# Layer one and its queries moved ahead of the loop, loads moved to SP, fewer rows gathered ahead

## The chip, the cores and the metric

One core of one Trainium2 chip runs the whole program. The metric is the device time of one execution in microseconds. The runs shown of the kernel before took 163.35, 163.71 and 167.54 us; their median is 163.71.

## The reference, cut to what matters

32 sequences (B) of 32 tokens (T) with 256 features (D), float32. Four layers follow each other, each added to its input:

```python
x = x + einsum('bct,bcd->bdt', x, W0[cond])                     # layer 0: mixes the 32 tokens of a sequence
x = x + x @ W1.T + ((x @ A1[id].T) @ B1[id].T) * s1[id]          # layer 1: dense plus a rank-16 adapter per sequence
q, k, v = x @ Wq.T, x @ Wk.T, x @ Wv.T                           # layer 2: 8 query heads, 4 key heads of 32
q, k = rope(rms(q)), rope(rms(k))                                # positions kv_lens[b] + t
k_blocks[blk, :, off], v_blocks[blk, :, off] = k, v              # the new rows go into a paged cache
p = softmax(where(allowed, q @ k_all.T / 16, -inf))              # a window of 128 keys behind each query
x = x + (p @ v_all) @ Wo.T
x = x + x @ W3[expert] + b3[expert]                              # layer 3: one of 16 experts per sequence
```

Sequences share the cache: a row that one sequence writes can lie in another one's window. So all new keys and values must be written before any sequence's 160 keys are read.

## The kernel before, in words

The five engines each run a list of instructions written out by hand in its order; semaphores tie them together. There is no planner. TensorE does the matmuls and transposes (`tr`), ScalarE (`act`) copies PSUM banks out and takes exponentials, VectorE (`dve`) does norms, masks and minima, GpSimd (`pool`) issues the indirect gathers and small products, and SP issues plain loads and writes.

**Ahead of the loop.** TensorE mixes (`mix_down`, L999) into x1T, the turned state after layer 0. `compose` (L1039) multiplies (I + W1) and B1 into the weights of K and V, so that `project_kv` (L1062) takes keys and values from x1T and xaT, the adapter's scaled low-rank state, without layer 1's result. The kernel before does the same for the queries: `compose(0, ...)` gives WqT and BQ, and `project_q` (L1074) takes three matmul terms per tile. Layer 1's own result x2T comes from `layer1(k)` (L1049), k from 0 to 3, and is first needed where VectorE adds it (L957); its four rounds stand in the loop, at X2_STEP.

**The cache.** Each sequence has a window of 11 blocks of 16 rows, and the 352 blocks are handled in three units of 128. `load_blocks(i)` (L429) gathers a unit's keys or values (i even or odd, 1 MB each); `permute(i)` (L581, ScalarE) reorders them into `window`; SP's `write_window(u)` (L342) writes 2 MB to `kv_rows` in HBM. SP also writes the new rows there (L357). Which 160 rows a sequence reads is found by `find_new_rows` (L1032) and four rounds of shift and select by the bits of the window's offset (L451 to L456, GpSimd), turned by `turn_rows` (L1087) into indices rowA and rowB.

**The loop.** It runs over n, one sequence per step, in groups g of four (B4). `gather_a(b)` (L477, issue at L483) brings 128 rows of sequence b into kvA(b), which has a place for every sequence; `gather_b(g)` brings the last 32 rows of four sequences at once. TensorE, in iteration n, does scores(n+1) (L1166), then `turn_ka(g)` (L1144) when n = 4g-3, `turn_kb(g)` when n = 4g-2, a turn of queries at Q_STEP, turn_probs(n-3), pv(n-4), and behind these the output projection (L1223, n-8) and layer 3 (L1236, n-9). `turn_ka(g)` waits for the rows of sequences 4g to 4g+3, one after the other. VectorE, in iteration n, takes the minimum of scores(n) with the mask (L947), then writes the inverse sum ri of sequence n-2 (L932, semaphore s_ri). ScalarE, in iteration n, takes exponentials of n, one distance row, and copies turned probabilities. GpSimd, in iteration n, waits for ri of n-2, forms the tail probabilities (L514), and then gathers:

```python
            nxt = FIRST
            for n in range(B + 2):
                ...
                    pool.wait_ge(s_ri, k + 1)                  # k = n - 2
                ...
                while nxt < min(B, n + AHEAD):
                    gather_a(nxt)
                    nxt += 1
```

SP loads experts behind the third write of a window; layer 3 waits for them.

Of the kernel before, what the change touches and what calls it, by code (L numbers as in the profile page):

```python
# [33 lines left out]
P = 128  # L34
B, T, D = 32, 32, 256
KC = D // P
# [31 lines left out]
AHEAD = 10  # L68
FIRST = 8
X2_STEP = (1, 3, 6)  # L70
LAST_UNIT = (3, 4)
# [51 lines left out]
def program(nc, x, cond, adapter_idx, table, kv_lens, expert_ids, W0, W1, A1, B1, s1, Wq, Wk, Wv, Wo, q_norm, k_norm,  # L123
# [10 lines left out]
    with ctx:  # L134
# [5 lines left out]
        def C(name, parts=P, a=0, b=None):  # L140
# [12 lines left out]
        BKV, BQ = natA, sb("BQ", [P, D])  # L153
# [94 lines left out]
                   flat(kvn[:, :, :]), flat(We_own[:, :, :, :].rearrange("p e c o -> p e (c o)"))]  # L248
# [66 lines left out]
        Q_BANK, Q_STEP = (5, 6, 1, 1), (2, 10, 14)  # L315
# [8 lines left out]

        @block.sync
        def _(sp):
# [11 lines left out]
            sp.dma_start(nat[:, :, 1, :], Wq.rearrange("(c p) d -> p c d", p=P)).then_inc(s_qw, 16)  # L338


# [21 lines left out]
            write_window(2, 4)  # L362
# [29 lines left out]
        def _(pool):  # L392
# [42 lines left out]
            for i in range(4):  # L435
                load_blocks(i)
# [12 lines left out]
            pool.wait_ge(s_rowf, 1)  # L449
            a, w = 1, WROWS  # L450
            for k in (3, 2, 1, 0):  # L451
                w -= 1 << k
                link(ptt(rows[:, 2, 0:w], rows[:, a, (1 << k):(1 << k) + w], rows[:, a, 0:w], ALU.subtract))  # L453
                link(pool.tensor_scalar(rows[:, 2, 0:w], rows[:, 2, 0:w], bits[0:B, k:k + 1], None, ALU.mult))
                link(ptt(rows[:, 1 - a, 0:w], rows[:, 2, 0:w], rows[:, a, 0:w], ALU.add))
                a = 1 - a  # L456
            assert a == 1
            pool.sem_inc(s_rowf, 1)

# [17 lines left out]
            def gather_a(b):  # L477
                if b == B // 4:
                    pool.wait_ge(s_perm[3], 1)
                if b == B // 2:  # L480
                    pool.wait_ge(s_winw[2], 64)
# [11 lines left out]
            for i in (4, 5):  # L493
                load_blocks(i)
# [26 lines left out]
        def _(act):  # L521
            act.dma_start(cst[:, cols.early:], consts[:, cols.early:]).then_inc(s_cst, 16)
            act.wait_ge(s_x, 32)
            act.dma_start(natA[:, :], A1.rearrange("n r d -> (n r) d")).then_inc(s_ab, 16)
            for oc in range(KC):
                act.dma_start(natB[:, oc, :].rearrange("p (n r) -> p n r", r=RANK),
                              B1[:, oc * P:(oc + 1) * P, :].rearrange("n o r -> o n r")).then_inc(s_bb, 16)
            act.dma_start(adp_i[:, :], adapter_idx.partition_broadcast(P)).then_inc(s_adp, 16)
            act.dma_start(scal[:, :], s1.unsqueeze(1).broadcast_to([ADAPTERS, RANK])).then_inc(s_adp, 16)
            for j, w in enumerate((q_norm, k_norm)):  # L530
                act.dma_start(ns[:, j, 0, :], w.partition_broadcast(P)).then_inc(s_norms, 16)
            act.dma_start(ids_i[:, :], expert_ids.unsqueeze(0)).then_inc(s_ids, 16)
            act.dma_start(nat[:, :, 3, :], Wo.rearrange("(c p) d -> p c d", p=P)).then_inc(s_wo_l, 16)
# [40 lines left out]
            for u in range(4):  # L574
                n = P if u < NU else NWI
                act.wait_ge(s_diag, u + 1)
                act.activation(diag[0:n, u, 0:n], C("ident", n, 0, n), ACT.Copy, scale=tab[0:n, u:u + 1]).then_inc(s_diag, 1)
            keep(4, WkvT[:, :, :], square(1))
            keep(4, BKV[:, :], bank[3][:, 0:D])

# [52 lines left out]
            def keep_x2(k):  # L633
                act.wait_ge(s_l1, k + 1)
                act.copy(x2T[:, k % 2, 512 * (k // 2):512 * (k // 2) + 512], bank[(0, 7)[k % 2]][:, :]).then_inc(s_x2, 1)
# [23 lines left out]
            keep(8, WoT[:, :, :], bank[3][:, :].rearrange("p (c o) -> p c o", c=2))  # L659
            root_q(2)  # L660
            keep_q(0)
            keep_qn(3)
            root_q(3)
# [33 lines left out]
            for n in range(B + TURN_TAIL):  # L697
# [38 lines left out]
        def _(dve):  # L736
# [162 lines left out]
            scale_down(0)  # L899
            dve.wait_ge(s_cnt, 1)  # L900
            step(stt(wr[0:NWI, 1, :], bank[7][0:NWI, 448:448 + BLOCK], 0.0, wr[0:NWI, 2, :], ALU.is_equal, ALU.mult))
            tt(wr[0:NWI, 3, :], wr[0:NWI, 1, :], wr[0:NWI, 0, :], ALU.mult).then_inc(s_val, 1)
            dve.wait_ge(s_tr, 1)
            rotations(1)
            scale_down(1)
# [3 lines left out]
            dve.wait_ge(s_nrow, 1)  # L909
            step(stt(rows[:, 0, :], bank[7][0:B, 0:WROWS], 0.0, C("win_row", B), ALU.is_equal, ALU.mult))  # L910
            tt(rows[:, 1, :], rows[:, 0, :], bank[7][0:B, 0:WROWS], ALU.add).then_inc(s_rowf, 1)  # L911

            for part in (BY_ROOT, COS, SIN, ADD):
                k_part[0][part]()
            for part in (SUMS, BY_ROOT, COS, SIN, ADD):
                k_part[1][part]()
            dve.wait_ge(s_rowT, 1)
            ts(rowA[:, :], bank[7][:, 200:200 + B], 1.0, None, ALU.subtract).then_inc(s_rowi, 1)
            for q in range(B4):
                ts(rowB[T * q:T * q + T, :], bank[7][0:KB, 240:240 + B].rearrange("p (n b) -> p n b", b=B4)[:, :, q],  # L920
                   1.0, None, ALU.subtract).then_inc(s_rowi, 1)
            masks(0)
# [62 lines left out]
        def _(pe):  # L985
# [63 lines left out]
            def layer1(k):  # L1049
                oc, h = k % 2, k // 2  # L1050
                if k == 0:
                    pe.wait_ge(s_wtA, 10)
                if k < 2:
                    pe.wait_ge(s_qk, NT)
                else:
                    pe.wait_ge(s_x2, k - 1)
                o = bank[(0, 7)[k % 2]]
                for kc in range(KC):
                    mm(o[:, :], W1T[:, kc, oc * P:(oc + 1) * P], x1T[:, kc, 512 * h:512 * h + 512], start=(kc == 0), stop=False)  # L1059
                mm(o[:, :], BT[:, oc * P:(oc + 1) * P], xaT[:, 512 * h:512 * h + 512], start=False, stop=True).then_inc(s_l1, 1)  # L1060
# [13 lines left out]
            def project_q(i):  # L1074

                if i == 0:
                    pe.wait_ge(s_wtA, 8)
                if i == 3:
                    pe.wait_ge(s_rowi, 5)
                for t in (2 * i, 2 * i + 1):  # L1080
                    o = bank[(5, 6, 0, 7)[i]][:, (t % 2) * D:(t % 2) * D + D]
                    for kc in range(KC):
                        mm(o, x1T[:, kc, t * P:(t + 1) * P], WqT[:, kc, :, :].rearrange("p s c -> p (s c)"), start=(kc == 0), stop=False)  # L1083
                    i_ = mm(o, xaT[:, t * P:(t + 1) * P], BQ[:, :], start=False, stop=True)
                i_.then_inc(s_qp, 1)
# [14 lines left out]
            turn_square(2, nat, 1, [(s_qw, 16)])  # L1100
            pe.wait_ge(s_w1i, KC)
# [3 lines left out]
            broadcast_blocks()  # L1105
            down(0)
            count_overwrites()
# [3 lines left out]
            find_new_rows()  # L1111
            project_kv(0, 1)
            project_kv(1, 0)
            project_kv(1, 1)
            compose(0, 5, lambda oc: WqT[:, oc, :, :].rearrange("p s c -> p (s c)"))
            turn_rows()
            project_q(0)
            project_q(1)
            pe.wait_ge(s_kvk, 4)
            pe.wait_ge(s_vk, 2)  # L1120
            turn_square(1, nat, 0, [])
            for oc in range(KC):
                i_ = tr(bank[2][:, oc * P:(oc + 1) * P], natB[:, oc, :], ident)
            i_.then_inc(s_wt, 1)
            pe.wait_ge(s_wop, KC)
            for s in range(GS):
                for oc in range(KC):
                    c0 = s * D + oc * P
                    i_ = tr(bank[3][:, c0:c0 + P],
                            wo_s[:, oc, s * KV:(s + 1) * KV], ident)  # L1130
            i_.then_inc(s_wt, 1)
            def turn_ka(g):
# [3 lines left out]
                else:  # L1136
                    pe.wait_ge(s_wtA, 11)
# [50 lines left out]
            def pv(n):  # L1188
# [25 lines left out]
            def project(g):  # L1214
# [4 lines left out]
                else:  # L1219
                    pe.wait_ge(s_x2, 4)  # L1220
# [86 lines left out]
```

## Time and profile before

| What | us |
|---|---|
| median of the runs shown | 163.71 |
| the profiled execution's own time | 164.17 |
| its span | 162.5 |
| busy: TensorE, VectorE, ScalarE, GpSimd | 129.9, 100.0, 94.7, 82.1 |

The profiled execution stands 0.46 us above the median. What lies around its span is 1.67 us. The page cuts the span into 40 slices of 4.06 us; a digit is the busy share in tenths (9 is 90% or more), and PEclk is the granted clock of TensorE in tenths of full speed:

```profile
PE   0020889999989981998948997899999999999972
ACT  0004556969363486267599377395977877767110
PEclk9999999999999997589975899999999999999999
DMA  3992995091369434950235977778878776565741
```

The slices from the 16th to the 23rd (65 to 93 us) are the first eight sequences of the loop. A busy time is an average over stages with different limits, so the sections below go by stretches and by single instructions. Starts and durations are in us.

### The profile page before, as it was taken

How to read it: one execution, taken by the hardware profiler on the slowest of the kernel's cores; microseconds unless marked ns; L12 is line 12 of the kernel's file. 1: busy time of each engine (PE TensorE's matmuls, PEld its weight loads, DVE VectorE, ACT ScalarE, POOL GpSimd, SP SyncE). 2: the span in 40 equal slices, each digit the busy share in tenths (PEclk: the TensorE clock that was granted, in tenths of full speed). 3: DMA queues.
4: the chain of work that ended last, by engine and by line, in shares of the span. 5: the costliest groups of instructions: out<-in, count | busy, mean ns of one | idle time of the engine just before them, and what ended most of it. 6: DMA issues, size and time to landing. Idle time of an engine off the chain costs nothing.

```text
span 162.5 us, 4249 instructions
## 1 busy us (share of the span) xinstructions
PE 129.9 (80%) x1414; PEld 90.3 (56%) x1414; DVE 100.0 (62%) x376; ACT 94.7 (58%) x288; POOL 82.1 (51%) x121
## 2 busy tenths in 40 slices
PE   0020889999989981998948997899999999999972
PEld 0010878599968860434424464475665757665651
DVE  0767830479851911528566278568879888988421
ACT  0004556969363486267599377395977877767110
POOL 2667800008847777803957057838778771314100
PEclk9999999999999997589975899999999999999999
DMA  3992995091369434950235977778878776565741
GB/s 91 319 236 61 388 421 240 4 444 73 120 267 385 147 111 105 375 206 2 69 97 195 388 209 221 242 237 232 232 198 233 231 214 177 158 162 167 188 137 34
DMA packets 21727, 32.57 MB, mean 200 GB/s; under 512 B 5162, under 2 KB 18730, under 8 KB 20682
## 3 DMA queue, kind: packets, MB, share of 16 engines
q1 hardware_dynamic: 15536, 19.76, 38.0%
q0 software_dynamic: 2960, 11.67, 21.5%
q10 hardware_dynamic: 3210, 0.87, 2.3%
q8 instruction: 11, 0.18, 0.5%
q14 instruction: 10, 0.08, 0.2%
HBM read 23.91 MB, written 8.39 MB: 199 GB/s over the span
## 4 chain that ended last, share of the span: by engine, by line
PE 62%; DMA 8%; DVE 8%; issue 8%; ACT 7%; SPq 6%; DVEq 0%
PE bank L1166 6%; PE bank L1236 5%; PE bank L1223 5%; PE bank L1059 5%; PE bank L1070 5%; PE bank L1083 4%; DMA kvn<-in_L_cond_weights,cond_i 4%; PE bank L1008 4%; PE bank L1182 4%; PE bank L1199 3%; PE bank L1231 3%; DMA We<-in_L_cond_W 3%; ACT blkp L590 2%; PE bank L1043 2%; DVE pr L936 2%
## 5 line engine op out<-in xcount | busy, mean ns | idle before, releaser
L706 ACT ACTIVATE pr<-S,nb 128x160 f32<-128x160 f32 x64 | 27.1, 430 | 5.7 <-DVE nb L947 5.7
L947 DVE CUSTOM_DVE_ANT_0 S<-bank,mask 128x160 f32<-128x160 f32 x64 | 18.0, 317 | 15.6 <-PE bank L1166 15.1
L936 DVE TENSOR_SCALAR pr<-pr,ri 128x128 f32<-128x128 f32 x64 | 25.6, 439 | 1.1
L514 POOL TENSOR_TENSOR prB<-pr,ri 128x64 f32<-128x64 f32 x32 | 9.7, 304 | 29.0 <-DVE ri L932 28.7
L483 POOL DMA_INDIRECT blkp<-kv_rows,rowA x16 | 16.5, 1029 | 7.1 <-DMA kv_rows<-blkp 4.8
L1166 PE MATMUL bank<-KT,QT 32*64 32x160 f32 x256 | 18.5, 335 | 1.9 <-issue 1.0
L483 POOL DMA_INDIRECT kvA<-kv_rows,rowA x16 | 16.4, 1023 | 6.4 <-issue 3.4
L693 ACT COPY PTA<-bank 128x256 f32<-128x256 f32 x32 | 11.8, 369 | 5.2 <-PE bank L1182 5.2
L1182 PE MATMUL bank<-cst,pr 128*128 128x128 f32 x64 | 13.4, 291 | 0.8 <-DVE pr L936 0.3
L1166 PEld LDWEIGHTS bank<-KT,QT 32*64 32x64 f32 x256 | 7.8, 136 | 9.4 <-issue 5.6
L706 ACT ACTIVATION_READ_ACCUMULATOR pr<-S,nb 128x1 f32 x64 | 12.6, 196 | 0.0
L453 POOL TENSOR_TENSOR rows<-rows 32x168 f32<-32x168 f32 (+3 forms) x4 | 2.5, 637 | 16.7 <-DVE rows L911 16.5
L1059 PE MATMUL bank<-x1T,W1T 128*128 128x512 f32 x16 | 10.9, 818 | 0.0
L1008 PE MATMUL bank<-mix,xin 128*128 128x128 f32 x32 | 6.4, 392 | 5.3 <-issue 5.3
L1182 PEld LDWEIGHTS bank<-cst,pr 128*128 128x128 f32 x64 | 7.3, 143 | 5.8 <-issue 5.1
L996 PE MATMUL bank<-cst,nat 128*128 128x128 f32 x12 | 2.3, 324 | 10.3 <-DMA nat<-in_L_cond_Wv 10.3
L544 ACT ACTIVATE nat<-cst,hi 128x160 f32<-128x160 f32 x24 | 10.4, 433 | 0.0
L1070 PE MATMUL bank<-WkvT,x1T 128*128 128x128 f32 x64 | 9.9, 277 | 0.0
L1223 PE MATMUL bank<-oT,WoT 128*128 128x128 f32 x64 | 9.3, 288 | 0.5 <-DVE oT L965 0.5
L535 ACT ACT_TABLE_LOAD x1 | 1.3, 1283 | 14.3 <-issue 14.3
L1008 PEld LDWEIGHTS bank<-mix,xin 128*128 128x128 f32 x32 | 6.2, 304 | 5.7 <-issue 5.7
L1083 PE MATMUL bank<-WqT,x1T 128*128 128x256 f32 x32 | 8.3, 382 | 0.6 <-ACT BQ L539 0.6
(206 smaller groups left out, 307.7 us busy)
## 6 DMA issues: line engine op xcount, KB each, us to landing
We<-in_L_cond_W SPq DMA_DIRECT2D x16, 256.0 KB
kvn<-in_L_cond_W SPq DMA_DIRECT2D x16, 256.0 KB, 3.6
kv_rows<-blkp SPq DMA_DIRECT2D x1, 2048.0 KB, 6.5
kv_rows<-blk SPq DMA_DIRECT2D x1, 2048.0 KB, 7.4
kv_rows<-blkp SPq DMA_DIRECT2D x4, 512.0 KB, 4.5
xin<-in_x SPq DMA_DIRECT2D x2, 512.0 KB, 5.5
kv_rows<-kvn SPq DMA_DIRECT2D x2, 512.0 KB, 2.8
be<-in_L_cond_b SPq DMA_DIRECT2D x32, 32.0 KB
```

The lines of the kernel that those rows point to most:

```text
L483: pool.indirect_dma_start(out=kvA(b, slice(0, 2 * KV)), out_offset=None, in_=written(b), in_offset=bass.IndirectOffsetOnAxis(ap=rowA[:, b: ...
L693: act.copy(dst, bank[5 + seq % 2][:, 0:2 * P].rearrange("p (u r) -> p u r", u=2)).then_inc(s_pts, 1)
L706: act.activation(pr[:, n // B4 % 2, u, n % B4, :], S[:, n % 2, u, :], ACT.Exp, bias=nb[:, n % 4, u:u + 1], scale=-1.0, accum_out=rs[:, n % ...
L936: ts(e_, e_, ri[:, n % 8, u:u + 1], None, ALU.mult).then_inc(s_pn, 1)
L947: dve.tensor_tensor_reduce(S[:, n % 2, u, :], bank[2 + (2 * n + u) % 3][:, 0:KEYS], mask[:, n, :], -SCALE, 3e38, ALU.add, ALU.min, nb[:, n ...
L1008: i_ = mm(bank[(5, 6, 4, 0)[2 * h + c]][:, t * P:(t + 1) * P], xin[:, 4 * h + t, c * P:(c + 1) * P], mix[:, 4 * h + t, :], start=True, sto ...
L1059: mm(o[:, :], W1T[:, kc, oc * P:(oc + 1) * P], x1T[:, kc, 512 * h:512 * h + 512], start=(kc == 0), stop=False)
L1070: mm(o, x1T[:, kc, tile], WkvT[:, kc, w], start=(kc == 0), stop=False)
L1083: mm(o, x1T[:, kc, t * P:(t + 1) * P], WqT[:, kc, :, :].rearrange("p s c -> p (s c)"), start=(kc == 0), stop=False)
L1166: i_ = mm(bank[2 + i % 3][GS * T * k:GS * T * k + GS * T, 0:KEYS], QT[h, g, j, :], KT[h, g % 2, j, :], start=True, stop=True)
L1182: i_ = tr(bank[5 + seq % 2][:, u * P:(u + 1) * P], src, ident)
L1223: i_ = mm(bank[7][:, oc * P:(oc + 1) * P], WoT[:, s, oc * P:(oc + 1) * P], oT[:, g % 2, :, s, :], start=(s == 0), stop=(s == GS - 1))
```

## The change

What it does, in seven edits:

- **Loads**: ScalarE issues only the late constants. A1, B1, the adapter's indices and scalings, the norms, the experts' indices and Wo go on SP's queue, behind x, Wk and Wv.
- **Layer 1 ahead**: `layer1` writes bank k; all four rounds and their copies (`keep_x2`) stand ahead of the loop. W1 and B1 are turned earlier. X2_STEP is gone.
- **Queries from x2T**: `project_q` takes two terms from x2T with plain WqT. compose(0, ...), BQ and their copies are gone.
- **Rows**: the shift and select moves from GpSimd to VectorE, as two instructions a round instead of three, ahead of the rotations and K's norm. rowA and rowB are made ahead of the second half of K's norm.
- **Third unit**: all six block loads go in one row; the fifth lands in QT. permute(4) and (5) stand ahead of the loop on ScalarE, after WoT and ahead of keep_qn(2). LAST_UNIT is gone, and the third window is written in one piece instead of four.
- **Gathers**: FIRST goes from 8 to 4 and AHEAD from 10 to 6.
- **Order**: diagonals and broadcasts earlier, turns of queries at n = 11 and 15 instead of 10 and 14, and changed places of permutes and distances.

The diff, cut to its core:

```diff
-AHEAD = 10
-FIRST = 8
-X2_STEP = (1, 3, 6)
-LAST_UNIT = (3, 4)
+AHEAD = 6
+FIRST = 4
...
-                   flat(kvn[:, :, :]), flat(We_own[:, :, :, :].rearrange("p e c o -> p e (c o)"))]
+                   flat(QT[:, :, :, :].rearrange("p n b c -> p n (b c)")), flat(We_own[:, :, :, :].rearrange("p e c o -> p e (c o)"))]
...
-        Q_BANK, Q_STEP = (5, 6, 1, 1), (2, 10, 14)
+        Q_BANK, Q_STEP = (5, 6, 1, 1), (2, 11, 15)
...
             sp.dma_start(nat[:, 1, 2, :], Wv).then_inc(s_kvw, 16)
+            sp.dma_start(natA[:, :], A1.rearrange("n r d -> (n r) d")).then_inc(s_ab, 16)
+            sp.dma_start(nat[:, :, 1, :], Wq.rearrange("(c p) d -> p c d", p=P)).then_inc(s_qw, 16)
             sp.dma_start(nat[:, :, 0, :], W1.rearrange("(c p) d -> p c d", p=P)).then_inc(s_w1, 16)
...
+            sp.dma_start(nat[:, :, 3, :], Wo.rearrange("(c p) d -> p c d", p=P)).then_inc(s_wo_l, 16)
...
-            write_window(2, 4)
+            write_window(2, 1)
...
-            for i in range(4):
+            for i in range(6):
                 load_blocks(i)
...
-            pool.wait_ge(s_rowf, 1)
-            a, w = 1, WROWS
-            for k in (3, 2, 1, 0):
...
             for b in range(FIRST):
                 gather_a(b)
-            for i in (4, 5):
-                load_blocks(i)
...
             keep_k(0)
...
             root_k(0)
+            keep_k(1)
             permute(2)
-            keep_k(1)
+            root_k(1)
+            keep_v(0)
             for j in (1, 2, 3):
                 distance(0, j)
-            root_k(1)
-            keep_v(0)
             keep_v(1)
+            keep_x2(0)
+            keep_x2(1)
             permute(3)
-            keep(5, WqT[:, :, :, :].rearrange("p k s c -> p k (s c)"), square(0))
-            keep(5, BQ[:, :], bank[5][:, 0:D])
             keep_qn(0)
             root_q(0)
             keep_qn(1)
-            keep(6, W1T[:, :, :], square(1))
-            keep(7, BT[:, :], bank[2][:, 0:D])
+            keep_x2(2)
             root_q(1)
+            keep_x2(3)
+            keep(7, WoT[:, :, :], bank[4][:, :].rearrange("p (c o) -> p c o", c=2))
+            permute(4)
+            permute(5)
             keep_qn(2)
...
+            scale_down(1)
+            a, w = 1, WROWS
+            for k in (3, 2, 1, 0):
+                w -= 1 << k
+                step(tt(rows[:, 2, 0:w], rows[:, a, (1 << k):(1 << k) + w], rows[:, a, 0:w], ALU.subtract))
+                step(stt(rows[:, 1 - a, 0:w], rows[:, 2, 0:w], bits[0:B, k:k + 1], rows[:, a, 0:w], ALU.mult, ALU.add))
+                a = 1 - a
...
-                i_ = mm(o, xaT[:, t * P:(t + 1) * P], BQ[:, :], start=False, stop=True)
+                        i_ = mm(o, x2T[:, kc, t * P:(t + 1) * P], WqT[:, kc, :, :].rearrange("p s c -> p (s c)"),
+                                start=(kc == 0), stop=(kc == KC - 1))
...
+            layer1(0)
+            layer1(1)
             project_q(0)
             project_q(1)
+            layer1(2)
+            layer1(3)
```

## Rows read from the trace of the kernel before

**Rows 1.** Busy time by stretch: start:end, us, each engine, clock, DMA share, GB/s.
```profile
core 0: us, PE busy (x) PEld busy (x) DVE busy (x) ACT busy (x) POOL busy (x), PEclk, DMA share, GB/s
118.90:127.79 8.89, 8.70 (x144) 5.68 (x141) 7.69 (x34) 7.10 (x29) 7.12 (x10) 1.00 0.77 211
...
136.69:162.50 25.81, 21.50 (x363) 14.24 (x359) 15.36 (x63) 10.47 (x41) 4.63 (x11) 0.99 0.50 144
```

**Rows 2.** Timeline of TensorE, turn_ka and pv: start, us, what, idle before.
```profile
74.72 0.49 PE L1144 MATMUL bank<-cst,kvA 128*128 128x128 f32 x3
...
83.72 0.44 PE L1199 MATMUL bank<-PTA,kvA 128*32 128x64 f32 x8 [2.05 <-ACT PTA L693]
84.84 1.12 PE L1144 MATMUL bank<-cst,kvA 128*128 128x128 f32 x4
97.60 0.66 PE L1144 MATMUL bank<-cst,kvA 128*128 128x128 f32 x4
109.39 0.66 PE L1144 MATMUL bank<-cst,blkp 128*128 128x128 f32 x4
118.90 0.66 PE L1144 MATMUL bank<-cst,blkp 128*128 128x128 f32 x4
```

**Rows 3.** Timeline of all engines behind scores(18).
```profile
118.47 0.50 PE L1166 MATMUL bank<-KT,QT 32*64 32x160 f32 x8
118.58 0.42 DVE L957 TENSOR_TENSOR x3T<-bank,x2T 128x256 f32<-128x256 f32 x1 [0.47 <-PE bank L1223]
120.53 0.16 DVE L932 RECIPROCAL ri<-rs 128x2 f32<-128x2 f32 x1
120.77 0.29 POOL L514 TENSOR_TENSOR prB<-pr,ri 128x64 f32<-128x64 f32 x1 [0.18 <-DVE ri L932]
121.21 1.00 POOL L483 DMA_INDIRECT blkp<-kv_rows,rowA  x1
```

**Rows 4.** Gathers of L483: landing at 121 to 131, then 49 to 62 us.
```profile
DMA to landing us min/median/max: 3.5/3.9/4.2
DMA to landing us min/median/max: 2.7/3.2/6.5
```

**Rows 5.** TensorE by stretch: start:end, us, busy, granted clock, DMA share, GB/s.
```profile
60.00:61.00 1.00, 0.32 (x3) 1.00 0.44 115
...
63.00:64.00 1.00, 0.00 (x0) 0.56 0.39 111
...
69.00:70.00 1.00, 1.00 (x2) 0.52 1.03 434
...
83.00:84.00 1.00, 0.28 (x8) 0.80 0.11 41
...
90.00:91.00 1.00, 1.00 (x3) 0.78 1.06 418
```

**Rows 6.** The chain of work that ended last: start, us, what.
```profile
48.85 0.43 PE bank L1084 x2
...
64.99 0.81 PE bank L1166 x8
65.80 3.71 PE bank L1059 x4
...
72.11 1.91 PE bank L1059 x4
74.02 0.87 PE bank L1060 x2
```

**Rows 7.** Timelines of ScalarE, VectorE and TensorE where the mixing starts.
```profile
14.28 1.28 ACT L535 ACT_TABLE_LOAD   x1 [14.28 <-issue]
15.79 1.72 ACT L561 COPY mix<-xaT 32x128 f32<-32x128 f32 x4
...
12.15 1.16 DVE L832 COPY mix<-xaT 32x128 f32<-32x128 f32 x4
...
16.73 6.40 PE L1008 MATMUL bank<-mix,xin 128*128 128x128 f32 x32 [5.34 <-issue]
```

**Rows 8.** Timelines of ScalarE and GpSimd: a permute, the first gather.
```profile
44.70 1.90 ACT L590 COPY blk<-kvA 128x2048 f32<-128x2048 f32 x1
...
49.32 1.06 POOL L483 DMA_INDIRECT kvA<-kv_rows,rowA  x1 [2.62 <-DMA kv_rows<-kvn]
```

More of the change, by code:

```diff
@@ L323, in program, with load_x @@
         out_rows = out.rearrange("b t d -> (b t) d").rearrange("(n p) d -> n p d", p=P)
+        def load_x(engine, j):
+            engine.dma_start(xin[:, 4 * j:4 * j + 4, :],
+                             x.rearrange("b c t -> (b c) t").rearrange("(n p) t -> p n t", p=P)[:, 4 * j:4 * j + 4, :]) \
+                .then_inc(s_x, 16)
         @block.sync
@@ L568, in _ @@
                 act.copy(tab[0:n, u:u + 1], tab_i[0:n, u:u + 1]).then_inc(s_diag, 1)
+            for u in range(4):
+                n = P if u < NU else NWI
+                act.wait_ge(s_diag, u + 1)
+                act.activation(diag[0:n, u, 0:n], C("ident", n, 0, n), ACT.Copy, scale=tab[0:n, u:u + 1]).then_inc(s_diag, 1)
+            keep_x1(1)
             keep(2, AT[:, :, :], bank[3][:, 0:D].rearrange("p (c o) -> p c o", c=KC))
@@ L573, in _ @@
                          bank[2][:, kc * D:(kc + 1) * D].rearrange("p (g s d) -> p s g d", g=G, s=GS)).then_inc(s_wtA, 1)
[L574 to L577, printed above, removed]
             keep(4, WkvT[:, :, :], square(1))
             keep(4, BKV[:, :], bank[3][:, 0:D])
+            keep(5, W1T[:, :, :], square(2))
+            keep(6, BT[:, :], bank[0][:, 0:D])
             def permute(i):
@@ L634, in keep_x2 @@
                 act.wait_ge(s_l1, k + 1)
[L635 removed]
+                act.copy(x2T[:, k % 2, 512 * (k // 2):512 * (k // 2) + 512], bank[k][:, :]).then_inc(s_x2, 1)
             keep_k(0)
@@ L654, in _ @@
             keep_qn(1)
-            keep(6, W1T[:, :, :], square(1))
-            keep(7, BT[:, :], bank[2][:, 0:D])
+            keep_x2(2)
             root_q(1)
+            keep_x2(3)
+            keep(7, WoT[:, :, :], bank[4][:, :].rearrange("p (c o) -> p c o", c=2))
+            permute(4)
+            permute(5)
             keep_qn(2)
-            keep(8, WoT[:, :, :], bank[3][:, :].rearrange("p (c o) -> p c o", c=2))
+            keep_qn(3)
             root_q(2)
+            root_q(3)
             keep_q(0)
-            keep_qn(3)
-            root_q(3)
             act.activation(warm[:, 1:2], eps[:, 0:1], ACT.Exp)
@@ L902, in _ @@
             tt(wr[0:NWI, 3, :], wr[0:NWI, 1, :], wr[0:NWI, 0, :], ALU.mult).then_inc(s_val, 1)
+            scale_down(0)
+            dve.wait_ge(s_nrow, 1)
+            step(stt(rows[:, 0, :], bank[7][0:B, 0:WROWS], 0.0, C("win_row", B), ALU.is_equal, ALU.mult))
+            step(tt(rows[:, 1, :], rows[:, 0, :], bank[7][0:B, 0:WROWS], ALU.add))
+            scale_down(1)
[5 more added lines that the diff above has]
+                a = 1 - a
+            assert a == 1
+            dve.sem_inc(s_rowf, 1)
             dve.wait_ge(s_tr, 1)
             rotations(1)
-            scale_down(1)
             rotations(0)
@@ L921, in _ @@
                    1.0, None, ALU.subtract).then_inc(s_rowi, 1)
+            for part in (SUMS, BY_ROOT, COS, SIN, ADD):
+                k_part[1][part]()
             masks(0)
@@ L1050, in layer1 @@
                 oc, h = k % 2, k // 2
[L1051 to L1057, printed above, removed]
+                if k == 3:
+                    pe.wait_ge(s_vk, 1)
+                elif k:
+                    pe.wait_ge(s_kvk, 2 * k)
                 for kc in range(KC):
-                    mm(o[:, :], W1T[:, kc, oc * P:(oc + 1) * P], x1T[:, kc, 512 * h:512 * h + 512], start=(kc == 0), stop=False)
-                mm(o[:, :], BT[:, oc * P:(oc + 1) * P], xaT[:, 512 * h:512 * h + 512], start=False, stop=True).then_inc(s_l1, 1)
+                    mm(bank[k][:, :], W1T[:, kc, oc * P:(oc + 1) * P], x1T[:, kc, 512 * h:512 * h + 512], start=(kc == 0), stop=False)
+                mm(bank[k][:, :], BT[:, oc * P:(oc + 1) * P], xaT[:, 512 * h:512 * h + 512], start=False, stop=True).then_inc(s_l1, 1)
             def project_kv(v, i):
@@ L1104, in _ @@
             compose(1, 3, lambda oc: WkvT[:, oc, :])
-            broadcast_blocks()
+            count_overwrites()
             down(0)
-            count_overwrites()
+            turn_square(2, nat, 0, [(s_wtA, 4)])
+            for oc in range(KC):
+                i_ = tr(bank[0][:, oc * P:(oc + 1) * P], natB[:, oc, :], ident)
+            i_.then_inc(s_wt, 1)
+            find_new_rows()
             down(1)
```

83 lines of the change are left out of this document (24 added, 59 removed).

## The prediction

> **What bounds the kernel now.** I read the work per stretch first, then the timelines of TensorE, VectorE and GpSimd around one group of four sequences, then the granted clock. In the last two thirds TensorE is the bound: a group takes 8.89 us and TensorE is busy 8.70 of them; the 25.81 us from the last group's key turning to the end hang on it too [rows 1]. The mark I count by is turn_ka(g), the first thing in each group that needs gathered rows. It starts at 74.72, 84.84, 97.60, 109.39 and 118.90 for g = 1 to 5 [rows 2], then at 127.79 and 136.69, where the stretches of rows 1 end and begin: spacings of 10.1, 12.8, 11.8, 9.5, 8.9 and 8.9. So the first groups hold some 9 us above the later pace; that is where the change aims, since layer one (four rounds between the scores) and two of the permutes sit there.
>
> **The step that decides: AHEAD 10 to 6.** GpSimd, in its iteration n, first waits for the inverse sums of sequence n-2 (s_ri), forms prB, and then gathers up to sequence n+AHEAD-1. TensorE runs turn_ka(g) in its iteration 4g-3, right after scores(4g-2), and it needs the rows of sequence 4g+3. Before, those were gathered in GpSimd's iteration 4g-6. Now they are gathered in iteration 4g-2, behind ri(4g-4), and VectorE writes that only after it has read scores(4g-2). So the last gather of a group can't start before TensorE has issued the scores directly ahead of the wait, and nothing else on TensorE lies between: the engine stands still for the whole trip.
>
> The trip's length is in the trace. With T the start of scores(18) at 118.47, VectorE adds x3 at 118.58, and after a softmax multiply, a mask and two minima gives ri(16) at 120.53; GpSimd's prB(16) follows at 120.77 and its next gather at 121.21, which is T+2.74 [rows 3]. That slot today fetches sequence 27; it will fetch 23, which turn_ka(5) wants. Landing takes 3.9 us in the median here (3.5 to 4.2), 3.2 around 50 us [rows 4]. So the rows are there at T+6.6 where turn_ka starts at T+0.43 today (118.90): **a stall of 6.2 us**. A second way gives the same: gather 27 lands today at 121.21+3.9 = 125.1, and turn_ka(6) starts at 127.79, so 2.7 us are to spare; four iterations later is 8.9 us later, and 6.2 are missing.
> The Trainium skill (DMA: Bandwidth & Descriptors, Anatomy of one DMA — SWDGE (gpsimd) path) fits 2.0 us plus bytes over 436e3; for 128 KB that is an estimate of 2.3 us, and each stall would be 1.6 us shorter, the time some 11 us lower. The trace's duration is used.
>
> **Clock after the stall.** TensorE's granted clock fell twice. Its last work before the first fall ends at 60.3, and the means of the stretches (0.56 in 63 to 64, 0.52 in 69 to 70) put half clock (1.2 GHz) from 63.1 to 70.0; the second time an idle stretch of 2.05 us ends at 83.72 [rows 2], and 0.80 and 0.78 put half clock from 83.6 to 90.4 [rows 5]: 6.8 us each time. Four layer-one matmuls take 3.71 us in the first stretch and 1.91 after it [rows 6]. A stall of 6.2 us is longer than either idle stretch before a fall (2.8 and 2.05). If the clock falls 2.8 us into it, 3.4 us of work come at half speed and half of them are lost; if at its end, 6.8. I take 1.9 us per stall, near the first; the ends are 0 and 3.2.
> Against it stands one place: TensorE is idle for 5.34 us before 16.73 [rows 7], and the page's slices show no lower clock there. The Trainium skill (TensorE: Matmul & The Clock Gate, HAM oscillation — how this bites in real kernels) tells of a loop with a wait for a DMA per tile that starts cold every time; by that each group pays. By the row alone none would.
>
> **Ahead of the loop, a gain.** ScalarE issues its loads until 14.28, loads a table and copies its mix quarters from 15.79, though VectorE had the turned matrix and copied its own quarters at 12.15; mix_down starts at 16.73, 0.94 behind ScalarE's first copy [rows 7]. With the loads on SP that copy starts at 12.15 and mix_down at 13.1: 3.6 us earlier. SP's own queue grows by nine small loads, but behind x, Wk and Wv; adp, scal and the norms may come a little later, for angles and masks that VectorE needs only 6 us on. Bounds 0 to 3.6; I take 3.6.
>
> TensorE from 13.1: mixing 6.4, turns and broadcasts 1.4, composing for K and V 2.8, down twice 3.6, turning W1 and B1 0.7, new rows 1.5: 29.7. Four projections of 2.68 and the row turn: 40.7. (These pieces are the chain's, one after the other from 16.73 to 44.18, less the waits.) Gone are the composition for the queries, 2.6, and the BQ matmuls, 0.43 for each of 8 tiles, 3.4. New here are four rounds of layer one at 1.91+0.87 = 2.8 each, 11.1 [rows 6]: 46.3 after two; x2 kept 46.9; queries 0 and 1 to 50.4; two more rounds to 55.9.
>
> The row selection is eight instructions on VectorE, 0.35 each like its two of 32x176 today, 2.8 in place of GpSimd's 9.9, but now stands ahead of the rotations and K's norms. Those start at about 33.2 and end at 44.5 for 45.6 today; the new rows land some 3.6 later, so the first gather, which waited 2.62 us for them, goes at 48.2 for 49.32 [rows 8]. A gain of 1.1, with no one waiting for it.
>
> **Then it is lost on ScalarE.** permute(4) and (5), 1.90 each [rows 8], now stand ahead of keep_qn(2). Keeping x2 ends at 56.5, WoT 57.0, the permutes 60.8, both query copies with squares 63.0, root 63.9, keep_q 64.5, the exponential's table 65.9, KT and its tail 67.3: scores(0) at 67.6 for 64.99 [rows 6] (durations as ScalarE has them today: 0.5 a copy or square of 512, 1.5 for the table with its first use). **+2.6** (bounds 0 and +4.5), with layer one done.
>
> **The loop, mark by mark.** turn_ka(1) needs gather 7, behind prB(0). From scores(0): S, root and cosines 3.1, S(1), masks, sines and halves 2.6, S(2) and ri 0.7, to the gather 0.6, landing 3.9: 10.9 in all; today 9.7. It starts at 78.5, **+3.8**.
> turn_ka(2): three steps at the pace of ScalarE (two exponentials 0.83, distance 0.33, copies 0.5: 1.7 a step), the trip 6.6: 11.7 to 12.3 for 10.1; **+1.9**.
> turn_ka(3): TensorE's work without layer three, 8.46-1.66 = 6.8, and the trip less 0.3, since three of the four turnings are done while the fourth waits, 6.3: 13.1 for 12.8, with the clock 15.0; **+2.2**.
> turn_ka(4): 8.46+6.3 = 14.8, with the clock 16.7, for 11.8; **+4.9**. turn_ka(5): for 9.5, **+7.2**. turn_ka(6) and (7): for 8.9, **+7.8** each. From there on no gather is left; only the clock costs, **+1.9**.
> Sum: 3.8+1.9+2.2+4.9+7.2+7.8+7.8+1.9 = **+37.5**. The profiled execution took 164.17, so 201.7; the median of the runs shown is 0.46 lower: **201**.
>
> Edits at nothing: turn_q at 11 and 15 removes waits of 0.4 for keep_kb, under the stalls. Window two in one write and the experts behind it, which SP issues from 86 on today, now come from about 61; both are hidden, and the 4.8 us that gather 16 waited for it fall away under the same trip. Uncover them and they are worth up to some 6 us, which the spacings above 8.9 already hold.
>
> **Rivals.**
> - The stalls come, the clock stays up: 37.5 less 6 times 1.9 is 26.1, 190. For it speaks 16.73. Chance 0.2.
> - The trip is much shorter, because ri comes early when VectorE isn't held by x3 (2.7 us landings, S and ri in 1.2): about 4 us a stall, 170 to 183. The x3 add waits for the projection that ends at T, so I give it 0.06.
> - **Faster**: the lookahead doesn't bind and the gain ahead of it shows. This decides once the last gather of a group lands before TensorE is at turn_ka, that is if the rows above are read an iteration wrong by three or more. Then turn_ka(1) comes at about 71, six groups of 8.9 and the 25.8 behind give a span of 150, with some 3 us of fill about 154 as time. Everything else in the change speaks for it (layer one out of the loop, experts early). Chance 0.09.
> - No change: a short stall cancels that gain. 0.04.
>
> **Chances.** The forecast (195 to 209) 0.61, no clock 0.2, short trip 0.06, same 0.04, faster 0.09. What a measurement of this kernel can tell from no change is about 2%. Range 183 to 209: the first two with their bounds (landing 3.2 to 4.2, clock 0 to 3.2). Faster 0.09, same 0.04, slower 0.87.
>
> **What would show it.** Right: idle of about 6 us before the fourth transpose of each turn_ka for g = 2 to 7, ended by the gather's DMA; GpSimd's gather(4g+3) after scores(4g-2); clock at half behind each; spacings of 15 to 17; mix_down at about 13; first scores near 67.6. Wrong: spacings near 9 with no wait on kvA; scores(0) far from 67; or gathers that go out while TensorE is still an iteration back.

## The result and the profile after

**20.7% slower.** The changed kernel takes 196.76 us (median of 10 runs, 195.65 to 198.87) for 163.53 (161.78 to 168.03): ratio 1.2067, 95% interval 1.2011 to 1.2123. The profiled execution took 196.57, its span is 194.8. Here and below, medians and ranges are over all runs, the ratios go by each kernel's fast runs alone (a run over 1.5% above the fastest is counted as slow), and the traces of experiments 2 and 3 are of slow runs.

The page of the kernel after: TensorE and its clock in 40 slices, and the two groups of turn_ka (the line is now L1139), with busy us and mean ns, then idle us ahead of them and what ended it.

```profile
PE   0039999998995260774954983992992795699983
PEclk9999999999999755555695798597599589589999
...
L1139 PE MATMUL bank<-cst,blkp 128*128 128x128 f32 x16 | 6.4, 400 | 16.7 <-DMA blkp<-kv_rows,rowA 16.7
...
L1139 PE MATMUL bank<-cst,kvA 128*128 128x128 f32 x16 | 5.4, 395 | 14.0 <-DMA kvA<-kv_rows,rowA 14.0
```

From slice 16 on there is a hole per group in TensorE's row, and in or behind it a dip in its clock. Turn_ka, which waited for no gather in the kernel before, now waits 16.7+14.0 = 30.7 us for gathers, in all seven groups from g = 1 on. The loss is 33.2.

The same by stretch, for the stretches between two fourth transposes of turn_ka (g = 3 to 7) and from the last to the end:

```profile
core 0: us, PE busy (x) PEld busy (x) DVE busy (x) ACT busy (x) POOL busy (x), PEclk, DMA share, GB/s
105.42:120.80 15.38, 11.25 (x144) 6.88 (x144) 7.19 (x34) 7.31 (x29) 7.09 (x11) 0.83 0.42 129
120.80:136.88 16.08, 12.27 (x143) 7.37 (x144) 6.47 (x32) 7.52 (x29) 7.18 (x11) 0.71 0.42 124
136.88:152.03 15.15, 10.52 (x139) 6.35 (x140) 6.63 (x32) 6.81 (x27) 7.68 (x11) 0.84 0.46 139
152.03:167.85 15.82, 11.66 (x139) 6.88 (x139) 6.56 (x32) 6.55 (x26) 7.00 (x10) 0.72 0.42 123
167.85:194.80 26.95, 22.72 (x356) 14.74 (x356) 12.40 (x51) 10.22 (x39) 3.19 (x9) 0.93 0.40 112
```

Against [rows 1]: a group of the same 139 to 144 matmuls takes 15 to 16 us for 8.89. VectorE, ScalarE and GpSimd are busy for as long within 0.6 us, or for less; the DMA share fell from 0.77 to between 0.42 and 0.46, which speaks against contention for bandwidth (experiment 1 settles that). TensorE is busy for longer (10.5 to 12.3 us for 8.70) because its clock is lower, and idle for 3.8 to 4.6 on top. The last stretch, where no gather is left, costs 1.1 more.

One trip in the trace, TensorE alone from scores(18), then the other engines in the same time:

```profile
131.36 0.50 PE L1161 MATMUL bank<-KT,QT 32*64 32x160 f32 x8
131.79 0.33 PE L1139 MATMUL bank<-cst,blkp 128*128 128x128 f32 x1
133.88 0.48 PE L1139 MATMUL bank<-cst,blkp 128*128 128x128 f32 x1 [1.76 <-DMA blkp<-kv_rows,rowA]
136.13 0.47 PE L1139 MATMUL bank<-cst,blkp 128*128 128x128 f32 x1 [1.77 <-DMA blkp<-kv_rows,rowA]
136.88 0.47 PE L1139 MATMUL bank<-cst,blkp 128*128 128x128 f32 x1 [0.28 <-DMA blkp<-kv_rows,rowA]
...
133.43 0.16 DVE L926 RECIPROCAL ri<-rs 128x2 f32<-128x2 f32 x1
...
133.66 0.29 POOL L510 TENSOR_TENSOR prB<-pr,ri 128x64 f32<-128x64 f32 x1 [0.19 <-DVE ri L926]
...
134.10 0.99 POOL L481 DMA_INDIRECT blkp<-kv_rows,rowA  x1
```

This is the chain of [rows 3], with turn_ka at its end: scores at T = 131.36, ri at T+2.07, prB at T+2.30, the gather at T+2.74, its rows turned (the fourth transpose) at T+5.52. A landing is here and below the time from a gather's issue until its rows are there. Only the row index in the gather is another than before. The rows of the group come one by one, so the wait is spread over the second, third and fourth transposes. The longest single wait is in the first group, g = 1, where gather 7 is now the one that stands behind the first ri:

```profile
77.77 0.48 PE L1139 MATMUL bank<-cst,kvA 128*128 128x128 f32 x1 [5.37 <-DMA kvA<-kv_rows,rowA]
```

### The profile page after: what moved, and what is told of

Read it like the earlier page. It is cut to its first block, busy times and chain, and to the rows that moved or that the text cites. A ratio compares the mean times of both kernels' runs of the same rounds, so it can differ in the third digit from the quotient of the medians.

```text
span 194.8 us, 4184 instructions
## 1 busy us (share of the span) xinstructions
PE 138.1 (71%) x1386; PEld 90.9 (47%) x1386; DVE 98.0 (50%) x384; ACT 93.6 (48%) x286; POOL 71.9 (37%) x109
## 3 DMA queue, kind: packets, MB, share of 16 engines
q1 hardware_dynamic: 18170, 20.34, 33.2%
## 4 chain that ended last, share of the span: by engine, by line
PE 38%; DMA 18%; issue 16%; DVE 13%; POOL 12%; ACT 1%; POOLq 0%; DVEq 0%
PE bank L1229 6%; DMA blkp<-kv_rows,rowA 6%; PE bank L1177 5%; POOL kvA L481 5%; PE bank L1161 4%; POOL blkp L481 4%; PE bank L1224 4%; DMA kvn<-in_L_cond_weights,cond_i 4%; PE bank L1194 4%; PE bank L1002 3%; DMA kvA<-kv_rows,rowA 3%; POOL prB L510 3%; DMA kvB<-kv_rows,rowB 2%; PE bank L1205 2%; PE bank L1010 2%
## 5 line engine op out<-in xcount | busy, mean ns | idle before, releaser
L663 ACT COPY KT<-bank 128x512 f32<-128x512 f32 x8 | 4.7, 584 | 39.8 <-PE bank L1139 39.8
L976 DVE TENSOR_TENSOR nat<-bank,be 128x256 f32<-128x256 f32 x8 | 3.4, 423 | 38.4 <-PE bank L1229 38.4
L1161 PE MATMUL bank<-KT,QT 32*64 32x160 f32 x256 | 20.9, 382 | 1.6 <-DVE nb L941 1.2
L930 DVE TENSOR_SCALAR pr<-pr,ri 128x128 f32<-128x128 f32 x64 | 20.3, 357 | 1.1
L1139 PE MATMUL bank<-cst,blkp 128*128 128x128 f32 x16 | 6.4, 400 | 16.7 <-DMA blkp<-kv_rows,rowA 16.7
L1177 PE MATMUL bank<-cst,pr 128*128 128x128 f32 x64 | 16.1, 342 | 0.2
L1139 PE MATMUL bank<-cst,kvA 128*128 128x128 f32 x16 | 5.4, 395 | 14.0 <-DMA kvA<-kv_rows,rowA 14.0
L684 ACT COPY PTA<-bank 128x256 f32<-128x256 f32 x32 | 11.8, 369 | 5.7 <-PE bank L1177 5.7
L1139 PEld LDWEIGHTS bank<-cst,blkp 128*128 128x128 f32 x16 | 2.6, 160 | 20.4 <-DMA blkp<-kv_rows,rowA 17.6
L1177 PEld LDWEIGHTS bank<-cst,pr 128*128 128x128 f32 x64 | 9.1, 170 | 4.6 <-issue 3.2
L1139 PEld LDWEIGHTS bank<-cst,kvA 128*128 128x128 f32 x16 | 2.5, 169 | 17.2 <-DMA kvA<-kv_rows,rowA 16.0
```

The source lines that it names most:

```text
L684: act.copy(dst, bank[5 + seq % 2][:, 0:2 * P].rearrange("p (u r) -> p u r", u=2)).then_inc(s_pts, 1)
L930: ts(e_, e_, ri[:, n % 8, u:u + 1], None, ALU.mult).then_inc(s_pn, 1)
L1139: i_ = tr(bank[1][:, j * P:(j + 1) * P], kvA(b, slice(0, KV)), ident)
L1161: i_ = mm(bank[2 + i % 3][GS * T * k:GS * T * k + GS * T, 0:KEYS], QT[h, g, j, :], KT[h, g % 2, j, :], start=True, stop=True)
L1177: i_ = tr(bank[5 + seq % 2][:, u * P:(u + 1) * P], src, ident)
```

## The experiments

**1. The lookahead alone, put back.**

```diff
-AHEAD = 6
+AHEAD = 10
```

> The changed kernel with AHEAD back at 10 and nothing else (four sequences are still gathered ahead of the loop). Theory 1, the lookahead: the last gather of a group goes out four iterations earlier, the stalls at turn_ka (about 5 us in each of seven groups) and the half clock behind them are gone, and what is left is the rest of the change: turn_ka(1) at about 72, groups of about 9, a time of 154 (150 to 159), ahead of the kernel before. Rival, contention: what costs is the third window's 2 MB write and the experts beside the gathers, or the permutes ahead of the loop; then AHEAD moves little and the time stays above 180.

Measured: 154.81 us (153.23 to 154.89) beside 163.94 of the kernel before, ratio 0.9396 (0.9294 to 0.9498); it is 42 us faster than the changed kernel. No transpose of turn_ka waits. Its stretches, from turn_ka(1) to (2), (3) to (4) and (5) to (6):

```profile
core 0: us, PE busy (x) PEld busy (x) DVE busy (x) ACT busy (x) POOL busy (x), PEclk, DMA share, GB/s
71.61:80.12 8.51, 8.22 (x56) 4.20 (x54) 7.05 (x35) 7.01 (x29) 5.31 (x8) 0.50 0.70 215
88.62:99.89 11.27, 10.15 (x146) 6.73 (x144) 9.77 (x39) 8.45 (x33) 9.04 (x12) 0.92 0.53 156
109.17:117.99 8.82, 8.63 (x144) 5.61 (x140) 7.61 (x33) 7.09 (x29) 7.13 (x10) 1.00 0.75 220
```

The late group is back at 8.82, like [rows 1], with a DMA share of 0.75: contention isn't what costs. The remaining edits together gain 9.1 us, and one constant hid them: it costs more than the whole loss. Against [rows 2], turn_ka(1) to (6) come 3.1, 4.7, 9.0, 9.5, 9.7 and 9.8 us earlier (71.61, 80.12, 88.62, 99.89, 109.17, 117.99): the gain is made ahead of turn_ka(3), and only 0.8 is added later. The group of 11.27 is nearly as slow as the 11.8 there; why is open.

**2. The lookahead half way.** `AHEAD = 8`, all else as in the changed kernel.

> The changed kernel with AHEAD at 8. Theory 1: the gather goes out two iterations (4.5 us) earlier, so of a stall of 5.1 us some 0.6 is left in each of seven groups, too short for the clock to fall: the time of AHEAD 10 plus about 4, 156 to 163. Under the rival it stays above 180.

Measured: 163.81 (161.33 to 165.59), the two quickest of four 161.33 and 163.2; ratio 0.9881 (0.9742 to 1.002). That is at the slow end of what was expected or beyond it, and no difference from the kernel before is shown. One group of its TensorE and GpSimd:

```profile
111.42 0.50 PE L1161 MATMUL bank<-KT,QT 32*64 32x160 f32 x8
...
114.49 0.33 PE L1139 MATMUL bank<-cst,blkp 128*128 128x128 f32 x1 [2.09 <-DMA blkp<-kv_rows,rowA]
...
110.44 0.99 POOL L481 DMA_INDIRECT blkp<-kv_rows,rowA  x1
```

The gather goes at T-0.98 for T+2.74, so two iterations gave 3.7 us where 4.5 was expected, and its rows are turned 4.05 us after the issue for 2.78. What is left is a wait of 2.1 us ahead of the fourth transpose, not 0.6; the last four groups wait 1.9 to 2.5 us each. With 6, 8 and 10 the time is 196.8, 161.3 to 163.8 and 154.8 us: the first two iterations are worth 33 to 35 us, the next two 7 to 9, about what was left of the waits.

**3. The lookahead alone, in the old kernel.** `AHEAD = 10` to `6` in the kernel before, nothing else.

> The kernel before with AHEAD at 6 and nothing else. Theory 1: six groups (g = 2 to 7; group 1 is among the eight gathered ahead of the loop) get a stall of about 5 us and the half clock; group spacings of 15 to 16 in place of 8.9 late, less on top of the stalls already in the early groups: about +30, 187 to 198. Rival: the lookahead alone is harmless in the old order, under 170.

Measured: 200.21 (198.42 to 203.29), the quickest three of four 198.42 to 201.22; ratio 1.2155 (1.2014 to 1.2296). All are a little above what was expected. The waits of TensorE on gathers (us, count, mean of one):

```profile
PE bank L1144 <- DMA blkp<-kv_rows,rowA: 17.2, 13, 2.2
```

With those on the other gather buffer (9.9 us in 4) they come to 27.1. So the short lookahead needs none of the other edits to cost this much. With them the kernel is 2.5 to 3.4 us faster than so, not 9.1. One reason shows in the traces: here eight sequences are gathered ahead of the loop, and turn_ka(1) starts at 74.76 and waits for nothing, while the changed kernel, with FIRST at 4, waits 5.37 us there. With AHEAD at 10, FIRST at 4 brings no such wait (experiment 1); FIRST at 8 with AHEAD at 6 in the changed kernel wasn't run.

**4. The clock's share.** Idle products fill the stalls of the changed kernel; they write places that the transpose behind them overwrites.

```diff
+                    if g:
+                        for _ in range((0, 6, 6, 1)[j]):
+                            mm(bank[1][:, j * P:(j + 1) * P], ident, W1T[:, 0, 0:P], start=True, stop=True)
                     pe.wait_ge(s_kvA[b], 16)
```

> The changed kernel, with 13 idle products (128x128, results overwritten by the turnings) on TensorE inside each turn_ka for g of 1 or more: six ahead of the second wait, six ahead of the third, one ahead of the fourth. The stalls stay, the engine doesn't idle in them. Theory 1 with the clock's share: half clock costs 1.9 us a group of the loss, the filled stalls keep it at full, and the time falls by 8 to 13 us, to 184 to 189. If the clock's share is nil the time stays at 197 or rises by up to 3.

Measured: 187.17 (186.48 to 188.97), ratio 1.1412 (1.1279 to 1.1545). Three stretches between fourth transposes, columns as in experiment 1:

```profile
102.20:118.38 16.18, 14.78 (x169) 10.20 (x170) 7.23 (x34) 7.60 (x29) 7.11 (x11) 0.79 0.42 123
118.38:132.28 13.90, 12.16 (x169) 8.86 (x169) 6.57 (x32) 7.31 (x29) 7.74 (x11) 1.00 0.51 151
132.28:146.00 13.72, 11.54 (x165) 8.40 (x166) 6.60 (x32) 6.82 (x27) 7.46 (x10) 1.00 0.48 145
```

The last two stretches answer to 120.80 to 152.03 of the changed kernel: clock 1.00 for 0.71 and 0.84, 13.9 and 13.7 us for 16.1 and 15.2. The first answers to 105.42 to 120.80, and there the filling failed: clock 0.79, 16.2 us for 15.4. The products also lengthen the trip: the one that ends at 132.28 takes 6.07 us from its scores, for 5.52. So of the 42 us that the short lookahead costs by experiment 1, the slower clock behind the stalls is at least 9.6; the waits of 30.7 us come near the rest. TensorE gains time by doing useless work.

**5. The gather one step earlier in its iteration.** Same lookahead, but GpSimd gathers ahead of its wait for ri.

```diff
             for n in range(B + 2):
+                while nxt < min(B, n + AHEAD):
+                    gather_a(nxt)
+                    nxt += 1
...
-                while nxt < min(B, n + AHEAD):
-                    gather_a(nxt)
-                    nxt += 1
```

> The changed kernel (AHEAD 6), with the gathers of each GpSimd iteration put ahead of its wait for ri and its products, nothing else. Theory 1 says that the trip from the scores to the gather's landing sets the stall: the last gather of a group now follows prB(4g-5), about T+1.1 in place of T+2.74 (T: the start of scores(4g-2)), so each of seven stalls is 1.6 us shorter and the half clock somewhat shorter too: the time falls by 11 to 17, to 180 to 186. Rival: the number of sequences ahead counts by itself (DMA queue, buffers) and not what the gather waits for: the time stays within 3 of 197.

Measured: 180.44 (179.28 to 182.69), ratio 1.1072 (1.0929 to 1.1215); 16.3 us below the changed kernel.

```profile
118.43 0.50 PE L1161 MATMUL bank<-KT,QT 32*64 32x160 f32 x8
...
123.04 0.33 PE L1139 MATMUL bank<-cst,blkp 128*128 128x128 f32 x1 [1.51 <-DMA blkp<-kv_rows,rowA]
...
119.55 0.99 POOL L481 DMA_INDIRECT blkp<-kv_rows,rowA  x1
```

The gather leaves at T+1.12 for T+2.74, and the rows are turned at T+4.61 for T+5.52. That shows the queue at work: a gather needs nothing of ri, it only stands behind an instruction that does. The landing took 3.5 here, so 1.6 us on the issue gave 0.9 on the trip. The four groups from turn_ka(3) to (7) take 55.7 us for 62.4, so each gains 1.7 (spacings of 13.3 to 14.8 for 15.2 to 16.1), and the granted clock of its stretches is higher too (0.80 to 0.88 for 0.71 to 0.84).

That the time fell into the expected range is in part luck, because the first group was counted like the others. Gather 7 now goes out ahead of the loop's first wait for ri, at 58.65 for 74.42, and turn_ka(1) has no wait left:

```profile
58.65 0.95 POOL L481 DMA_INDIRECT kvA<-kv_rows,rowA  x1 [0.30 <-issue]
...
70.76 1.11 PE L1139 MATMUL bank<-cst,kvA 128*128 128x128 f32 x4
```

Of the 17.3 us between the two traces 6.4 are there at the end of turn_ka(1).

**6. The loads back on ScalarE.** Experiment 1, with the small loads (A1, B1, adapter indices, scales, norms, expert ids, Wo) issued by ScalarE as before.

```diff
-            sp.dma_start(natA[:, :], A1.rearrange("n r d -> (n r) d")).then_inc(s_ab, 16)
...
+            act.wait_ge(s_x, 32)
+            act.dma_start(natA[:, :], A1.rearrange("n r d -> (n r) d")).then_inc(s_ab, 16)
...
```

> The changed kernel with AHEAD 10, and the small loads (A1, B1, adp, scal, norms, ids, Wo) issued by ScalarE behind x again, as in the kernel before. Theory 1: mix_down starts at 16.7 in place of 14.0, and as TensorE works without a break from there to the last query projection, scores(0) and the end come 2.5 later: 154.8 becomes about 157.3 (156 to 158.5). Rival: the gain ahead is caught by VectorE's K norms or by the new rows' write, and the time stays at 154.8.

Measured: 158.3 (157.05 to 159.1), ratio 0.9683 (0.961 to 0.9757). ScalarE is through with its issues at 14.2 again and copies its mix quarters from 15.77; the mixing starts at 16.71:

```profile
16.71 1.62 PE L1003 MATMUL bank<-mix,xin 128*128 128x128 f32 x6 [5.46 <-issue]
```

That is [rows 7] again, and scores(0) is 3.1 us later than in experiment 1 (70.42 for 67.31), the end 3.1 as well. So 3.5 of the 9.1 us (3.1 by the traces) come from who issues the loads. The other 5.6 remain for layer one and the queries' composition, the row selection and the third unit together; they weren't tried apart.

**7. One permute back in the loop.** Experiment 1, with permute(5) behind distances(1) at n = 0 instead of ahead of keep_qn(2).

```diff
-            permute(5)
...
                     distances(1)
+                    permute(5)
```

> The changed kernel with AHEAD 10, and permute(5) (1.9 us of ScalarE) taken from its place ahead of keep_qn(2) into the loop, behind the distances at n = 0. Theory 1 (the two permutes are what puts scores(0) late): scores(0) comes 1.5 to 1.9 earlier, at about 65.6, and if the first steps have room on ScalarE the time falls by 1 to 1.9. Rival: the first steps of the loop are bound by ScalarE and VectorE themselves, the 1.9 us is paid there instead, and the time stays within 0.5 of 154.8.

Measured: 154.74 (154.44 to 155.15), ratio 0.9482 (0.9439 to 0.9526); no gain over 154.81. scores(0) does come earlier, at 66.16 for 67.31, and turn_ka(1) at 70.46 for 71.61; but 0.4 of that is there at turn_ka(0) already (60.37 for 60.80), ahead of the edit, so the permute's own share is 0.7, not the 1.5 to 1.9 expected. The gain is gone behind turn_ka(2), which waits for gather 11 (0.56 us, until 80.41): the third window is written at 71.81 for 60.92, and this gather, issued at 73.39, lands after 7.0 us for 3.7.

**8. The gap before the first scores filled.** Experiment 1, with 22 idle products between turn_ka(0) and turn_kb(0), where TensorE otherwise idles for 5.0 us.

> The changed kernel with AHEAD 10, and 22 idle products (128x128 into a bank that nothing reads) on TensorE between turn_ka(0) and turn_kb(0), where it waits 5.0 us for ScalarE. The profile with AHEAD 10 shows half clock over the six slices behind that wait. If the clock is the bound there, scores and turnings of the first eight steps go at full speed and the time falls by 2 to 5, to 150 to 153. Rival: the first steps wait for ScalarE and VectorE, TensorE's speed is hidden, and the time stays within 1 of 154.8.

Measured: 153.06 (152.76 to 154.56), ratio 0.9387 (0.9325 to 0.9448); 1.75 less than experiment 1, between the two expectations. First turn_ka(0) and 68 to 80 us of experiment 1, then of this one:

```profile
60.80 0.60 PE L1139 MATMUL bank<-cst,kvA 128*128 128x128 f32 x4
...
68.00:80.00 12.00, 10.51 (x73) 5.14 (x67) 10.12 (x45) 9.62 (x37) 5.19 (x8) 0.50 0.78 250
```

```profile
59.96 0.60 PE L1139 MATMUL bank<-cst,kvA 128*128 128x128 f32 x4
...
68.00:80.00 12.00, 10.21 (x65) 5.62 (x63) 10.39 (x42) 9.79 (x40) 6.30 (x10) 0.56 0.79 243
```

With the gap filled the clock holds at 1.00 until 69, and is at half from 70 on all the same: the first steps themselves leave gaps, as they wait for VectorE (1.50 us ahead of 69.59). Of the 1.7 us between the two traces 0.8 are there at turn_ka(0), before the first idle product; 1.3 are at turn_ka(1) (70.31 for 71.61). So about half of the gain isn't the filling's, and one run of experiment 1 (153.23) lies among these: that filling this gap gains time isn't shown.

**9. Both together.** Experiment 7 with 18 idle products.

> The changed kernel with AHEAD 10, permute(5) in the loop at n = 0, and 18 idle products in the wait ahead of turn_kb(0). The first alone gave 154.7 and 22 idle products alone 153.1. If the clock was what hid the earlier scores(0), both together give 151 to 152.5; if ScalarE and VectorE bind the first steps, 153 to 154.

Measured: 155.04 (153.53 to 156.06), ratio 0.9432 (0.9284 to 0.9581): no gain, and above both expectations. SP, GpSimd and TensorE around the third window's write:

```profile
71.28 0.33 SPq L359 DMA_DIRECT2D kv_rows<-blkp  x1
...
72.86 0.99 POOL L481 DMA_INDIRECT kvA<-kv_rows,rowA  x1
...
81.64 0.48 PE L1139 MATMUL bank<-cst,kvA 128*128 128x128 f32 x1 [2.32 <-DMA kvA<-kv_rows,rowA]
```

The 2 MB write goes at 71.28 for 60.92 in experiment 1, and gather 11, issued 1.6 us behind it, takes 8.7 us to land for 3.7 and is waited for. So permute(5) ahead of the loop puts scores(0) 0.7 us later by experiment 7, and the time is no worse for it, since this gather isn't late then.

## Why the prediction was right

Mark by mark, "after" being the start of the fourth transpose, against [rows 2] and the ends of [rows 1]; each value is the shift added since the mark before (that of scores(0) is part of turn_ka(1)'s):

| mark | forecast | measured |
|---|---|---|
| scores(0) | +2.6 (67.6) | +2.2 (67.20) |
| turn_ka(1), from the start | +3.8 (78.5) | +3.1 (77.77) |
| turn_ka(2) | +1.9 | +2.7 |
| turn_ka(3) | +2.2 | +2.0 |
| turn_ka(4) | +4.9 | +3.6 |
| turn_ka(5) | +7.2 | +6.6 |
| turn_ka(6) | +7.8 | +6.3 |
| turn_ka(7) | +7.8 | +6.9 |
| to the end | +1.9 | +1.1 |
| sum of the last eight | +37.5 | +32.3 |

**The count of iterations was right, and it decides.** The last gather of a group goes behind ri, which is behind the scores that TensorE has just issued. In groups 4 to 7 it is issued at T+2.74, forecast to the hundredth, because this chain stood in the trace of before and only the sequence it fetches changed; in groups 2 and 3 it is T+3.40 and T+3.82. Experiments 1 and 3 put the whole loss on this constant, 2 and 5 move the gather and the time follows.

**The landing was sized too long.** The step took 3.9 us, the median at 121 to 131 us of the kernel before. The last gather of a group was turned (the transpose that needs it began) 2.8 us after its issue in groups 2 to 5, and 3.3 and 3.2 after it in groups 6 and 7. This takes 0.6 to 1.1 us from each trip, over the six groups about the 5.2 us between 37.5 and 32.3. Why it lands sooner is open. Less traffic alone doesn't explain it: from issue to turning, the DMA share was 0.17, 0.16, 0.62 and 0.62 for the four that took 2.8 us, and 0.80 and 0.60 for the other two. The Trainium skill (DMA: Bandwidth & Descriptors, Anatomy of one DMA — SWDGE (gpsimd) path) has 2.0 us and bytes over 436e3, an estimate of 2.3 for these 128 KB: nearer to the 2.8 than the row was, and still below it.

**The wait isn't one.** "Idle of about 6 us before the fourth transpose" was wrong in its form: there are three waits of 1.76, 1.77 and 0.28, since the gathers of sequences 4g+1 and 4g+2 are late as well. From the end of the first transpose to the start of the fourth it is 4.8 us.

**The clock was right, and smaller.** It fell in or behind each stall: within the trip at 131.36, then

```profile
134.00:136.00 2.00, 0.35 (x1) 0.50 0.81 234
...
138.00:140.00 2.00, 2.00 (x20) 0.50 0.00 0
140.00:142.00 2.00, 2.00 (x25) 0.83 0.00 0
142.00:144.00 2.00, 2.00 (x65) 1.00 0.26 86
```

(windows of TensorE: us, busy, clock, DMA share, GB/s). It is at 1.2 GHz while TensorE still waits, so part of the slow spell falls on idle time and costs nothing. Experiment 4 gives at least 9.6 us over seven groups, 1.4 each, for the 1.9 used in six marks. The rival in which the clock stays up falls with it. The spell of 6.8 us, read from the kernel before, isn't a constant: from turn_ka(1) to (2) of the changed kernel the clock is 0.50 for all of 12.85 us, and in experiment 1 for all of 68 to 80. The Trainium skill (TensorE: Matmul & The Clock Gate, HAM oscillation — how this bites in real kernels) tells of a loop that waits for a DMA in every tile and starts every tile cold. The trace agrees: no group here was spared.

**Ahead of the loop** the steps held within a microsecond (the first six pieces of TensorE's sum add up to 29.5, not 29.7). The mixing started at 14.03 for 13.1: with its queue empty ScalarE waits for the turned matrix, and VectorE has that at 13.0, not at 12.15 as in [rows 7]; the first gather went at 49.05 for 48.2. ScalarE's column came out nearly as summed: second permute at 58.81, keep_qn at 60.61, scores(0) at 67.20.

```profile
13.10 1.69 ACT L546 COPY mix<-xaT 32x128 f32<-32x128 f32 x4 [10.44 <-DVE xaT L811]
...
14.03 5.62 PE L1002 MATMUL bank<-mix,xin 128*128 128x128 f32 x32 [2.31 <-DVE mix L817]
...
58.81 1.91 ACT L577 COPY blkp<-We 128x2048 f32<-128x2048 f32 x1
...
67.20 2.39 PE L1161 MATMUL bank<-KT,QT 32*64 32x160 f32 x20 [0.40 <-issue]
```

**The rival "faster"** was worked out as 154 for a lookahead that doesn't bind. Experiment 1 makes it so, and takes 154.8. Its terms were right (turn_ka(1) at 71.61 for "about 71", six groups of 9.2 on average for 8.9); its condition wasn't met.

**A sign was left out.** The list of what would show it names the wait for g = 2 to 7, though the mark of turn_ka(1) was worked out with the same trip: that group waits too, the 5.37 us above.

Open: which of layer one, the row selection and the third unit carry the 5.6 us, and what holds the group of 11.3 us in experiment 1.

## What to carry to other kernels

A lookahead is a budget of latency in iterations: count on which iteration's result each prefetch really stands in its queue, not where its index says, and compare what is left with the trip from there to its user. Here ten iterations hide the trip behind 8.9 us of work a group, eight leave some 2 us of it bare, and six all of it. Between eight and six each iteration costs some 17 us over seven groups, about its own length in each (a quarter of 8.9 us), and the clock behind it. When a bundle of edits comes out slow, undo the single constants first: here all other edits gained 9 us, and one constant hid them.

## What was not expected of the hardware

The granted clock in the profile can read 1.00 where TensorE goes at a slower pace. The mixing of the changed kernel, TensorE by microsecond (us, busy, clock, DMA share, GB/s):

```profile
15.00:16.00 1.00, 1.00 (x7) 1.00 0.12 24
...
17.00:18.00 1.00, 1.00 (x7) 1.00 1.02 356
18.00:19.00 1.00, 1.00 (x11) 1.00 0.99 401
```

The same matmuls go at 7 a microsecond and then at 11, with 1.00 beside both. The prediction held [rows 7] against a falling clock (idle for 5.34 us, 1.00 behind it), and by this pace such a row at the start of a kernel is weak evidence. That the slow pace is the clock isn't shown by a run here.

Filling the gaps with idle products brought the clock to 1.00 in four of the six groups of experiment 4 (0.87 and 0.79 in the other two). In experiment 8 it held over the filled gap and fell behind it, where the steps had gaps of their own.

A gather of 128 KB issued 1.6 us behind a write of 2 MB took 7.0 and 8.7 us to land (experiments 7 and 9), for 3.7 without the write.
